# Graph layer on one core: which pass writes the split transposed rows to DRAM

## What was changed

The first pass now stores the split transposed rows, which it has anyway, from its own `xTh` and `xTl`. The softmax pass loads them into rings of four and has no transposes, no rounding copy and no subtraction any more; it still normalizes the rows in their first layout. In the first pass, ScalarE waits for the stores of a buffer before it fills it again.

```diff
 # first pass, SyncE
+                def store_parts(a):
+                    sp.wait_ge(lo_r, a.t + 1)
+                    sp.dma_start(of_tile(xth_d, a.t), xTh[a.b]...).then_inc(xT_out[a.b], 16)
+                    sp.dma_start(of_tile(xtl_d, a.t), xTl[a.b]...).then_inc(xT_out[a.b], 16)
...
                 def step(a):
                     load_x(a.ahead(4))
                     load_small(a.ahead(3))
+                    store_parts(a)
                     store_roots(a.ahead(1))
                     store(a.ahead(-1))
 # first pass, ScalarE, first_parts
                     after(act, pq_p, ROWS * (a.t - 1))
+                    after(act, xT_out[a.b], 32 * a.uses())
 # softmax pass
-            xTh, xTl = ring2("xTh", 2, [P, 2, TILE], f32r), ring2("xTl", 2, [P, 2, TILE], f32r)
+            xTh, xTl = ring2("xTh", 4, [P, 2, TILE], f32r), ring2("xTl", 4, [P, 2, TILE], f32r)
 # softmax pass, SyncE, load_tile
                         sp.dma_start(roots[a.u][:, :], of_tile(st_d, a.t)).then_inc(x_in[a.u], 16)
+                        after(sp, k_p, a.t - 3)
+                        sp.dma_start(xTh[a.u]..., of_tile(xth_d, a.t)).then_inc(x_in[a.u], 16)
+                        sp.dma_start(xTl[a.u]..., of_tile(xtl_d, a.t)).then_inc(x_in[a.u], 16)
 # softmax pass, SyncE, store
-                    sp.wait_ge(lo_r, a.t + 1)
-                    sp.dma_start(of_tile(xth_d, a.t), xTh[a.b]...).then_inc(tile_out[a.b], 16)
-                    sp.dma_start(of_tile(xtl_d, a.t), xTl[a.b]...).then_inc(tile_out[a.b], 16)
 # softmax pass, TensorE
-                def transposes(a):
-                    if a.live():
-                        pe.wait_ge(xn_r, a.t + 1)
-                        after(pe, lo_r, a.t)
-                        turn(te, pT, xn[a.u], xT_p)
...
                 def keys(a):
-                    pe.wait_ge(lo_r, a.t + 1)
+                    pe.wait_ge(x_in[a.u], 64 * (a.i + 1))
                     after(pe, e_r, a.t)
-                    parts = (xTh[a.b], xTl[a.b])
+                    parts = (xTh[a.u], xTl[a.u])
...
                 def step(a):
                     keys(a)
-                    transposes(a.ahead(1))
                     exp_sums(a.ahead(-1))
 # softmax pass: first_parts (ScalarE) and rest (VectorE) are taken out, with their calls
```

More of the change, by code:

```diff
@@ L510, in build_gps @@
             x_in, small_in = sems("x_in", 4), sems("small_in", 4)
-            rows_out, st_out, c1_out = sems("rows_out", 2), sems("st_out", 4), sem("c1_out")
+            rows_out, xT_out, st_out, c1_out = sems("rows_out", 2), sems("xT_out", 2), sems("st_out", 4), sem("c1_out")
             stat_steps, stat_r, root_r, nmr_steps, norm_r, xn_r = (
@@ L539, in store_roots @@
                         sp.dma_start(row.rearrange("a (p r) -> (a p) r", r=ROWS), r2[a.u][:, :]).then_inc(st_out[a.u], 16)
+                def store_parts(a):
+                    sp.wait_ge(lo_r, a.t + 1)
+                    sp.dma_start(of_tile(xth_d, a.t), xTh[a.b][:, :, :].bitcast(f32).rearrange("p c n -> p (c n)")).then_inc(xT_out[a.b], 16)
+                    sp.dma_start(of_tile(xtl_d, a.t), xTl[a.b][:, :, :].bitcast(f32).rearrange("p c n -> p (c n)")).then_inc(xT_out[a.b], 16)
                 def store(a):
@@ L568, in _ @@
                     sp.wait_ge(rows_out[b], 32 * (TILES // 2))
+                    sp.wait_ge(xT_out[b], 32 * (TILES // 2))
                 for u in range(4):
@@ L759, in build_gps @@
             comb = ring2("comb", 2, [P, 2, HW])
-            pT, pK, pE = ps2("pT", [P, 2, TILE]), ps2("pK", [P, 2, TILE]), ps2("pE", [P, 2, TILE])
+            pK, pE = ps2("pK", [P, 2, TILE]), ps2("pE", [P, 2, TILE])
             pG, pC = ps2("pG", [P, 2, D]), ps2("pC", [P, 2, D])
@@ L764, in build_gps @@
             tile_out, g_in = sems("k_tile_out", 2), sems("k_g_in", 4)
-            xn_r, xT_p, hi_r, lo_r, xb_r = sem("k_xn_r"), sem("k_xT_p"), sem("k_hi_r"), sem("k_lo_r"), sem("k_xb_r")
+            xn_r, xb_r = sem("k_xn_r"), sem("k_xb_r")
             k_p, max_steps, max_r, e_r, eT_p, en_r, g_p, g_r = (sem(n) for n in (
@@ L779, in load_tile @@
                         sp.dma_start(roots[a.u][:, :], of_tile(st_d, a.t)).then_inc(x_in[a.u], 16)
+                        after(sp, k_p, a.t - 3)
+                        sp.dma_start(xTh[a.u][:, :, :].bitcast(f32).rearrange("p c n -> p (c n)"), of_tile(xth_d, a.t)).then_inc(x_in[a.u], 16)
+                        sp.dma_start(xTl[a.u][:, :, :].bitcast(f32).rearrange("p c n -> p (c n)"), of_tile(xtl_d, a.t)).then_inc(x_in[a.u], 16)
                 def load_pair(a):
@@ L792, in store @@
                         return
-                    sp.wait_ge(lo_r, a.t + 1)
-                    sp.dma_start(of_tile(xth_d, a.t), xTh[a.b][:, :, :].bitcast(f32).rearrange("p c n -> p (c n)")).then_inc(tile_out[a.b], 16)
-                    sp.dma_start(of_tile(xtl_d, a.t), xTl[a.b][:, :, :].bitcast(f32).rearrange("p c n -> p (c n)")).then_inc(tile_out[a.b], 16)
                     if a.fixed() and a.t == TILES - 1:
-                        sp.wait_ge(tile_out[1 - a.b], 48 * (TILES // 2))
+                        sp.wait_ge(tile_out[1 - a.b], 16 * (TILES // 2))
                     sp.wait_ge(xb_r, a.t + 1)
@@ L812, in _ @@
                 for b in range(2):
-                    sp.wait_ge(tile_out[b], 48 * (TILES // 2))
+                    sp.wait_ge(tile_out[b], 16 * (TILES // 2))
             @block.gpsimd
@@ L859, in base @@
                     dve.wait_ge(xn_r, a.t + 1)
-                    after(dve, tile_out[a.b], 48 * a.uses())
+                    after(dve, tile_out[a.b], 16 * a.uses())
                     v.scalar_tensor_tensor(xb[a.b][:, :, :], xn[a.u][:, :, :], KEEP * KEEP, xt[a.u][:, :, :], ALU.mult, ALU.add).then_inc(xb_r, 1)
@@ L892, in running_max @@
                     v.tensor_tensor(drop[a.b][:, :], kmax[1 - a.b][:, :], kmax[a.b][:, :], ALU.subtract).then_inc(max_r, 1)
[L894 to L900, removed]
                 def rest_of_messages(a):
@@ L923, in step @@
                     running_max(a)
-                    rest(a.ahead(1))
                     rest_of_messages(a.ahead(1))
@@ L930, in _ @@
                 alike(At(0, 0))
-                rest(At(0, 0))
                 rest_of_messages(At(0, 0))
@@ L957, in exp_sums @@
                     pe.wait_ge(en_r, a.t + 1)
+                    pe.wait_ge(xn_r, a.t + 1)
                     after(pe, g_r, a.t)
@@ L990, in step @@
                     exp_rows(a)
-                transposes(At(0, 0))
                 walk(pe, step)
@@ L1003, in normalize @@
                     if 0 in rows:
-                        act.wait_ge(x_in[a.u], 32 * (a.i + 1))
+                        act.wait_ge(x_in[a.u], 64 * (a.i + 1))
                         after(act, g_p, a.t - 3)
@@ L1011, in normalize @@
                         last.then_inc(xn_r, 1)
[L1013 to L1020, removed]
                 def first_of_messages(a):
@@ L1062, in step @@
                     first_of_messages(a.ahead(1))
-                    first_parts(a.ahead(1))
                     exps(a)
@@ L1071, in _ @@
                 first_of_messages(At(0, 0))
-                first_parts(At(0, 0))
                 walk(act, step)
```

## What the kernel has to compute

```python
xn = layernorm(x)
x = x + gnn(xn, edges, ew, W1, b1, W2, b2) + mix(xn)      # two graph convolutions; attention and gate
x = x + ffn(layernorm(x), weight, bias)
...
# mix
q, k, v = split(xn @ Wqkv)
k = softmax(k, axis=rows)                 # over all 50000 rows
out = q @ (k.T @ v)                       # for each of 8 heads
gate = sigmoid(gelu(xn_scaled @ Wg1 + bg1) @ Wg2 + bg2)
return out * gate @ Wproj + bproj
```

## Where the time went without the edit

| what | value |
|---|---|
| median of 3 runs (lowest, highest) | 3587.71 us (3584.85, 3588.9) |
| profiled execution, its span | 3586.5 us, 3584.8 us |
| busy over the span: PE, DVE, ACT, POOL | 90%, 77%, 60%, 53% |
| DMA moved | 887.02 MB, mean 247 GB/s |
| first pass, 500 to 600 us: PE, DVE, ACT busy | 90.08, 69.64, 59.19 us |
| softmax pass, 1200 to 1300 us: PE, DVE, ACT busy | 100.00, 81.58, 80.96 us |
| stores of `xTh`, `xTl` by the softmax pass | 98 each, 512.0 KB each |

### Its profile

One profiled execution on the slowest core, in us unless ns is written; L12 is line 12 of the kernel. 1 busy time (PEld: TensorE's weight loads), 2 busy tenths in 40 slices (PEclk: granted clock), 3 DMA queues, 4 the chain that ended last, 5 costly groups with the idle time before them and its releaser, 6 DMA issues. The chain is left out here.

```text
span 3584.8 us, 69905 instructions
## 1 busy us (share of the span) xinstructions
PE 3219.6 (90%) x17502; PEld 2717.1 (76%) x17502; DVE 2761.9 (77%) x7623; ACT 2133.0 (60%) x4024; POOL 1905.2 (53%) x1795
## 2 busy tenths in 40 slices
PE   8778889898869999999996989989989869999998
PEld 4467777677758888888885777777777757777777
DVE  8867666676558888888865777777777768999997
ACT  0055555555558888888863444445454437777776
POOL 0044444444446566656654555555555547777776
PEclk9889999999989999999998999999999989999999
DMA  1056656665579999999987999999999976777775
GB/s 43 8 162 203 197 197 199 197 206 197 186 250 320 314 321 318 318 314 321 320 251 254 293 292 295 292 292 294 293 296 292 292 229 213 249 247 249 248 249 183
DMA packets 467776, 887.02 MB, mean 247 GB/s; under 512 B 188662, under 2 KB 266423, under 8 KB 467727
## 3 DMA queue, kind: packets, MB, share of 16 engines
q1 hardware_dynamic: 386190, 781.92, 64.5%
q0 software_dynamic: 81536, 104.53, 14.9%
HBM read 470.27 MB, written 415.95 MB: 247 GB/s over the span
## 5 line engine op out<-in xcount | busy, mean ns | idle before, releaser
L1225 POOL DMA_INDIRECT agg_d<-m_comb,m_rowi x196 | 324.7, 1656 | 410.4 <-DMA agg_d<-m_comb,m_rowi 369.5
L837 POOL DMA_INDIRECT h_d<-k_comb,k_rowi x196 | 315.1, 1608 | 297.0 <-DMA h_d<-k_comb,k_rowi 141.6
L1488 POOL TENSOR_TENSOR f_x2b<-f_x,ffnb_row 128x256 f32<-128x256 f32 x392 | 358.6, 943 | 137.7 <-issue 75.3
L1582 PE MATMUL f_pA<-wabsT,f_absx 128*128 128x256 f32 x1568 | 370.2, 379 | 0.0
L731 ACT ACTIVATE g_qs<-g_pPQ,g_dv 128x256 f32<-128x256 f32 x392 | 183.6, 468 | 308.1 <-DMA h_d<-g_h 253.0
L961 PE MATMUL k_pG<-k_xn,k_en 128*128 128x256 f32 x1568 | 354.8, 380 | 1.4 <-ACT k_en L1051 1.4
L583 POOL TENSOR_TENSOR g_roots<-g_ve,minus_half 128x8 f32<-128x8 f32 x98 | 163.9, 1673 | 341.6 <-DVE g_ve L632 341.6
L1582 PEld LDWEIGHTS f_pA<-wabsT,f_absx 128*128 128x128 f32 x1568 | 297.6, 190 | 41.3
L203 PE MATMUL g_pPQ<-wpq_hi,g_xTh 128*128 128x512 f32 x784 | 320.5, 409 | 0.0
L961 PEld LDWEIGHTS k_pG<-k_xn,k_en 128*128 128x128 f32 x1568 | 290.7, 190 | 36.8 <-ACT k_en L1051 1.6
L203 PE MATMUL g_pPQ<-wpq_lo,g_xTh 128*128 128x512 f32 x784 | 312.6, 399 | 0.0
(11 more groups left out here) (251 smaller groups left out, 9572.8 us busy)
## 6 DMA issues: line engine op xcount, KB each, us to landing
h_d<-g_h SPq DMA_DIRECT2D x98, 528.0 KB, 5.6
m_h<-h_d SPq DMA_DIRECT2D x98, 528.0 KB, 4.8
g_xt<-in_x SPq DMA_DIRECT2D x98, 512.0 KB
q_d<-g_qs SPq DMA_DIRECT2D x98, 512.0 KB, 4.4
k_xt<-in_x SPq DMA_DIRECT2D x98, 512.0 KB
xth_d<-k_xTh SPq DMA_DIRECT2D x98, 512.0 KB, 4.5
xtl_d<-k_xTl SPq DMA_DIRECT2D x98, 512.0 KB, 5.4
agg_d<-k_xb SPq DMA_DIRECT2D x98, 512.0 KB, 6.1
```

The source lines that it names most:

```text
L837: pool.indirect_dma_start(h1_d[:, :], where, comb[a.b][:, c, :], None, compute_op=ALU.add).then_inc(scattered, 16)
L1225: pool.indirect_dma_start(agg2_d[:, :], where, comb[a.b][:, c, :], None, compute_op=ALU.add).then_inc(scattered, 16)
L1488: last = pool.tensor_tensor(x2b[a.b][:, r, :], x2[a.u][:, r, :], ffnb_row[:, :], ALU.add)
L1582: last = te.matmul(halves(pA)[:, r, :], absx[a.b][:, k, r * P:(r + 1) * P], wabsT[:, k, :], start=False, stop=r % 2 == 1 and k == 1)
```

## Forecast, written ahead of the run

The prediction took DMA to bound the softmax pass and a two-tile loop through SyncE's stores to bound the first pass. From 3588 us, plus 108, minus 10, it forecast 3686 us, between 3605 and 3780 us.

## Timing with the edit

Slower: a run takes 3.9% more time than it did.

The changed kernel takes 3726.88 us (median of 4 runs, 3722.11 to 3729.94) against 3586.28 us before: ratio 1.0393, 95% interval 1.0375 to 1.0411. It is slower by 140.6 us; 98 us had been forecast.

The account below looks back on a forecast made before the run.

Parts of the forecast that it names:

- the limit of the softmax pass: Softmax pass: DMA engines, full at 321 GB/s, hold the period, so removing the transposes gives back only some 10 us.
- the loop of the first pass: First pass: new stores ahead in SyncE's queue add 2.2 us to a loop over two tiles, about 108 us in all.
- My other bound: First pass: 2.64 MB a tile at 321 GB/s takes 8.2 us, already above the present period of 8.06 us.
- The rival: Both passes: first hides stores in idle DMA time, softmax gives back 101 us, about 3490 us; chance of faster 0.11.

## Review

### Why the total came out near, with one step wrong

**The main cause.** The first pass lost 71.8 us and the softmax pass 65.2 us. In the softmax pass a chain of scatter-adds into `h` took the place of TensorE as the limit: with the scatter-adds of every second tile of the changed kernel sent to another array, so that none waits for those of the tile just before it, that pass fell from 984.8 to 842.5 us, with the same bytes. In the first pass it was the place of the new stores in SyncE's order and the depth of the rings: with the stores behind those of the `h` rows and rings of four, the pass fell from 885.4 to 823.2 us, again with the same bytes. Order and rings were changed together.

**Step that failed: the limit of the softmax pass.** I had said that the pass is full on DMA at 321 GB/s, so that TensorE's relief gives back only 10 us. The pass took 65.2 us more. The failure was to take a DMA share of 1.02 for the end of what DMA can do. Here the share did not mark that end. With the scatter-adds alternating between two arrays the changed kernel moved 354 GB/s at a share of 1.07; and the kernel before, with the stores moved to the first pass and the transposes kept, dropped to 199 GB/s in its softmax pass and still took 921.0 us. The Trainium skill, Perfetto Trace Analysis, Identifying the Most-Contended Engine, says to rate DMA by the memory's throughput and not by occupancy, which the 16 engines make misleading. This case agrees: about 1.0 stood beside 296, 321 and, as 1.07, 354 GB/s.

**What held it in place of DMA.** GpSimd's timeline of the changed kernel (start, duration, instruction, idle time before it and releaser) shows the chain:

```profile
1508.45 1.63 POOL L845 DMA_INDIRECT h_d<-k_comb,k_rowi  x1 [1.98 <-ACT k_comb L1039]
1510.38 1.60 POOL L845 DMA_INDIRECT h_d<-k_comb,k_rowi  x1 [0.30 <-issue]
1512.29 1.01 POOL L833 DMA_INDIRECT k_xg<-q_d,k_info  x1 [0.30 <-issue]
1513.61 0.98 POOL L833 DMA_INDIRECT k_xg<-q_d,k_info  x1 [0.30 <-issue]
1518.40 1.63 POOL L845 DMA_INDIRECT h_d<-k_comb,k_rowi  x1 [3.81 <-ACT k_comb L1039]
...
1528.36 1.63 POOL L845 DMA_INDIRECT h_d<-k_comb,k_rowi  x1 [3.83 <-DVE k_rowi L889]
```

Two scatter-adds are issued in 1511.98 - 1508.45 = 3.53 us, and the next pair starts 1518.40 - 1511.98 = 6.42 us later, after landing: 9.95 us for this tile. (Over 1200 to 1800 us the mean of the second distance is 5.79 us.) The profile names the copy of the edge sums (`k_comb`) as the releaser. But that copy waits for the landing itself:

```profile
1517.47 0.60 ACT L1039 ACTIVATE k_comb<-k_pC 128x512 f32<-128x512 f32 x1 [1.00 <-DMA h_d<-k_comb,k_rowi]
```

It is of a later tile than the scatter that follows, and both are freed by one landing; that reading of the semaphores is mine, and what shows the chain is that with two arrays in turn ScalarE's 205.1 us of waiting vanish. The landings did not get shorter there (median 6.8 and 7.4 us for the two arrays, 1200 to 1800 us); what went was the wait for each of them. In the kernel before, the same distances were somewhat shorter:

```profile
1508.08 1.63 POOL L837 DMA_INDIRECT h_d<-k_comb,k_rowi  x1 [1.67 <-DMA h_d<-k_comb,k_rowi]
1510.01 1.59 POOL L837 DMA_INDIRECT h_d<-k_comb,k_rowi  x1 [0.30 <-issue]
...
1516.91 1.63 POOL L837 DMA_INDIRECT h_d<-k_comb,k_rowi  x1 [2.70 <-DMA h_d<-k_comb,k_rowi]
```

From the end of the second scatter to the next pair it was 1516.91 - 1511.60 = 5.31 us (mean of 1200 to 1800 us: 5.20 us), and the chain fitted into TensorE's tile: two arrays in turn in the kernel before left its softmax pass at 922.2 us. The waits on landings were visible there before the change, 124.4 us of GpSimd's idle time in 1020 to 1780 us, and I had put no price on them:

```profile
POOL h_d L837 <- DMA h_d<-k_comb,k_rowi: 124.4, 54, 3.3
```

**Step that was right in kind and too large: the loop of the first pass.** I had said that the new stores, ahead of the `h` rows in SyncE's queue, lengthen a loop over two tiles by 2.2 us, worth 108 us. The pass lost 71.8 us, which is 71.8 / 49 = 1.47 us over two tiles. SyncE's timeline of the changed kernel:

```profile
604.02 0.33 SPq L532 DMA_DIRECT2D g_info<-info_d  x1
604.54 0.36 SPq L543 DMA_DIRECT2D xth_d<-g_xTh  x1
605.00 0.38 SPq L544 DMA_DIRECT2D xtl_d<-g_xTl  x1
605.62 0.58 SPq L537 DMA_DIRECT2D st_d<-g_roots  x1
606.30 1.15 SPq L539 DMA_DIRECT2D r_d<-g_r  x1
607.70 0.33 SPq L553 DMA_DIRECT2D q_d<-g_qs  x1
608.22 0.33 SPq L555 DMA_DIRECT2D h_d<-g_h  x1
```

and ScalarE's wait for that store:

```profile
613.33 0.48 ACT L739 ACTIVATE g_qs<-g_pPQ,g_dv 128x256 f32<-128x256 f32 x1 [3.06 <-DMA h_d<-g_h]
```

From the info load to the store of the `h` rows it takes 4.20 us now and took 606.85 - 604.66 = 2.19 us before: 2.0 us more. From that store to ScalarE it takes 613.33 - 608.22 = 5.11 us, and took 5.45 us. Over 300 to 900 us the means are 4.26 us against 2.22 us, and 5.07 us against 5.52 us. So SyncE issues the store about 2.0 us later (two more stores, and the small stores behind them take 0.58 and 1.15 us to issue), while the landing is about 0.45 us shorter. By these means the loop grew by some 1.6 us, an estimate, which is near the measured 1.47 us; my 2.2 us was too large a term, above all because I had not expected a shorter landing. With the stores behind those of the `h` rows and rings of four, the first stretch was back at 2.25 us.

One thing I left out: ScalarE now also waits for the stores of `xTl` to land (119.3 us in all) before it fills a buffer of the split rows again. In most tiles it waits for the `h` rows after that, so the loop is the likelier cause, but as the same edit took both away, the share of this wait is not shown.

My other bound, that 2.64 MB a tile at 321 GB/s fill the period by themselves, was not what held in the changed kernel, at 885.4 / 98 = 9.03 us a tile: with the stores moved, the pass ran at 327 GB/s and was 9.6 us longer than before.

**The rival.** A gain to 3490 us needed both passes to take the traffic free. The idle DMA time does carry the stores (823.2 us for the first pass), and the softmax pass can give back the transposes (842.5 us with two arrays in turn). Each needs another edit than the change made, and no run has both.

**The sum.** 108 - 10 = 98 us against 71.8 + 65.2 = 137.0 us by the traces. The total lay between my 3605 and 3780 us, and as near as it did by luck: one term was too high by 36 us and the other, with the wrong sign, too low by 75 us, and the two partly cancelled.

**Still open.** With the changed kernel storing the split rows in the softmax pass in place of loading them, and still no transposes, that pass took 940.8 us in one run, so loads make the pass longer by 44 us. Issuing them at another place changed nothing (987.4 us). The next pair of scatter-adds started 5.79 us after the end of the one before beside loads, and 5.27 us beside stores (means of 1200 to 1800 us); why, no run shows. The Trainium skill, DMA: Bandwidth & Descriptors, Issuing engines are not separate DMA queues, says that transfers issued by SyncE and by GpSimd run on the same 16 engines and interleave. The trace agrees so far: with neither such loads nor stores ScalarE's wait for scatters is gone, and the pass takes 842.4 us.

### What to carry to other kernels

Before crediting a relief of the fullest engine, list every chain that repeats once a tile, among them read-modify-write transfers that wait for their own landing, and add up its issue and landing time: the next limit may sit within a few per cent. A DMA share near 1.0 need not be a ceiling; ask whether a run with fewer bytes would be faster. When transfers are added to an in-order queue, put them behind those whose landing somebody waits for, and give their buffers enough depth; here the two together gave back 62.2 of 71.8 us.

### What the hardware showed that I had not expected

The DMA rate at a share near 1.0 was not one number: 296 GB/s in the softmax pass after, 321 GB/s before, and 354 GB/s with two arrays in turn, on the same sizes of transfer. And removing work can slow a pass whose traffic stays: with stores in place of loads the softmax pass moved the same kind of bytes as before, without the transposes, and took 940.8 us (one run) where the kernel before took 919.6 us. Waits of those stores had changed with it, and why the chain was slower there is not shown.
